# Routed expert results scattered to token order, and their sum moved to GpSimd

## The diff under test

- Each row written to the sorted list carries four float32 values behind its 1024 bytes: its number, its two gates and its first expert. One load brings these of all 80 tiles back, and VectorE makes a gate and a destination row for every place.
- ScalarE applies the gate as it evicts a routed result, in two halves, to one of four buffers. GpSimd scatters each to a table in DRAM ordered by choice and token; unused places go to spare rows.
- The base of batches 6 and 7 (row plus bias) is made before the routed stage and stored with the others.
- In the last stage SyncE loads the base and the two routed halves of each batch, and GpSimd adds them, in the order 6, 5, 7, 0 to 4. Attention and shared results of batches 5 to 7 are added by VectorE on top.
- The attention of batches 5, 6 and 7 starts in units 48, 52 and 56; its projections for batch 5 come at the end of the routed stage; VectorE subtracts the maximum at the end of a unit.

The core of the diff:

```diff
@@ -26,17 +26,18 @@
-S_AT = {0: 2, 1: 7, 2: 12, 3: 17, 4: 22, 5: 49, 6: 54, 7: 59}
+S_AT = {0: 2, 1: 7, 2: 12, 3: 17, 4: 22, 5: 48, 6: 52, 7: 56}
+BASES = (6, 5, 7, 0, 1, 2, 3, 4)
...
-XB_AT = {2: 0, 6: 1, 9: 2, 13: 3, 19: 4, 27: 5}
+XB_AT = {2: 0, 6: 1, 9: 2, 13: 3, 19: 4, 27: 5, 36: 6, 42: 7}
...
-R_SIG, R_BEST, R_HOT, R_PREFIX_AT, R_GROUPS, R_SLOTS, R_GATES, R_TABLE = 12, 13, 14, 16, 16, 18, 20, 21
+R_SIG, R_BEST, R_HOT, R_PREFIX_AT, R_GROUPS, R_SLOTS, R_TABLE, R_ROWS = 12, 13, 14, 16, 16, 18, 21, 43
@@ -93,12 +99,12 @@
-        xs_dram = nc.dram_tensor("rows_by_slot", (NT * P, 2 * D), F16, kind="Internal").ap()
-        ys_dram = nc.dram_tensor("routed_by_slot", (NT * P, D), F32, kind="Internal").ap()
-        y2_dram = nc.dram_tensor("plus_shared", (B_FIRST * L, D), F32, kind="Internal").ap()
+        xs_dram = nc.dram_tensor("rows_by_slot", (NT * P, ROW // 2), F32, kind="Internal").ap()
+        yt_dram = nc.dram_tensor("routed_by_token", (KEPT_ROWS, D), F32, kind="Internal").ap()
+        y2_dram = nc.dram_tensor("plus_shared", (B * L, D), F32, kind="Internal").ap()
-        xs_pairs = xs_dram.rearrange("(r s) d -> r s d", s=2 * P)
-        ys_pairs = ys_dram.rearrange("(r t p) d -> r p t d", p=P, t=2)
+        xs_pairs = xs_dram.bitcast(F16).rearrange("(r s) d -> r s d", s=2 * P)
+        yt_rows = yt_dram[1:1 + 2 * B * L].rearrange("(k b t p) d -> k b p t d", k=2, p=P, t=TB)
@@ -203,7 +215,7 @@
-        ys = [wpart(5120 + i * 512, 512).rearrange("p (t d) -> p t d", t=2) for i in range(2)]
+        ys = [v.rearrange("p (t d) -> p t d", t=2) for v in (wpart(5120, 512), wpart(5632, 512), ga[:, :], gb[:, :])]
@@ -366,49 +375,55 @@
             y2_store(3)
+            sp.wait_ge(s["y2_stored"], 16 * 4)
+            sp.dma_start(acc_of(6), x_rows[6]).then_inc(s["acc_in"], 16)
             for e in (12, 13, 14, 15):
                 sp.wait_ge(scattered[e], 32 * (RAW_TILES[e][1] - RAW_TILES[e][0]))
                 raw(e)
+            sp.dma_start(carried, xs_dram.rearrange("(t p) d -> p t d", p=P)[:, :, D:]).then_inc(s["carried_in"], 16)
+
+            def base_store(b):
+                sp.wait_ge(s["acc_ready"], b + 1)
+                sp.dma_start(y2_rows[b], acc_of(b)).then_inc(s["y2_stored"], 16)
 
             def load_rows(r, q):
                 rows = xs_pairs[r] if isinstance(r, int) else xs_pairs[bass.ds(r, 1)].rearrange("a s d -> (a s) d")
-                sp.dma_start_transpose(r_xT[q].rearrange("p x k s -> p (x k) s"), rows).then_inc(xs_in[q], 16)
-
-            def store_rows(r, q):
-                sp.wait_ge(s["ry_done"], r + 1)
-                sp.dma_start(ys_pairs[r] if isinstance(r, int) else
-                             ys_pairs[bass.ds(r, 1)].rearrange("a p t d -> p (a t) d"), ys[q % 2]).then_inc(s[f"ys_stored{q % 2}"], 16)
-
-            sp.wait_ge(s["y2_stored"], 16 * 4)
+                sp.dma_start_transpose(r_xT[q].rearrange("p x k s -> p (x k) s"), rows[:, 0:2 * D]).then_inc(xs_in[q], 16)
...
+            base_store(6)
+            sp.wait_ge(s["y2_stored"], 16 * 5)
             load_rows(0, 0)
             load_rows(1, 1)
             y2_store(4)
-            sp.wait_ge(s["y2_stored"], 16 * 5)
+            sp.wait_ge(s["y2_stored"], 16 * 6)
+            sp.dma_start(acc_of(7), x_rows[7]).then_inc(s["acc_in"], 16)
+            base_store(7)
+            sp.wait_ge(s["y2_stored"], 16 * 7)
             load_rows(2, 2)
             load_rows(3, 3)
             y2_store(5)
 
-            LAG = 6
-
             def routed(r, q):
                 sp.wait_ge(s["ab_full"], 2 * r - 6)
                 load_rows(r, q)
-                store_rows(r - LAG, (q - LAG) % 4)
...
-            quads(sp, routed, 8, NR)
+
+            quads(sp, routed, 4, NR)
+            sp.wait_ge(s["out0_added"], 16)
             sp.wait_ge(s["ab_full"], 2 * NR)
-            for i in range(2):
-                sp.dma_start(acc[i], x_rows[B_FIRST + i]).then_inc(tail_in[i], 16)
-            for r in range(NR - LAG, NR):
-                store_rows(r, r % 4)
-            sp.wait_ge(s["out0_added"], 16)
-            for b in range(B_FIRST):
-                sp.dma_start(c_y[b], y2_rows[b]).then_inc(base_in[b // 2], 16)
+            for i, b in enumerate(BASES):
+                if b >= B_FIRST:
+                    sp.dma_start(acc_of(b), y2_rows[b]).then_inc(pick_in[i], 16)
+            sp.wait_ge(s["ry_done"], NR)
+            for i, b in enumerate(BASES):
+                if b < B_FIRST:
+                    sp.dma_start(c_y[b], y2_rows[b]).then_inc(pick_in[i], 16)
+            for q in range(4):
+                sp.wait_ge(y_sent[q], 32 * NR // 4)
+            for i, b in enumerate(BASES):
+                if i >= B_FIRST:
+                    sp.wait_ge(s["mixed"], i - B_FIRST + 1)
+                for k in range(2):
+                    sp.dma_start(picked[:, i % B_FIRST, k], yt_rows[k, b]).then_inc(pick_in[i], 16)
@@ -483,32 +501,30 @@
-                                                in_=xn16[:, t, :, :].rearrange("p x d -> p (x d)"),
+                                                in_=rows32[:, t, :],
...
-            pool.wait_ge(s["y2_stored"], 16 * B_FIRST)
+            pool.wait_ge(s["y2_stored"], 16 * B)
             pool.wait_ge(s["out0_ready"], 1)
-            pool.dma_start(y2_dram.rearrange("(b l) d -> b l d", l=L)[:, L - 1, :], out0[0:B_FIRST, :],
+            pool.dma_start(y2_dram.rearrange("(b l) d -> b l d", l=L)[:, L - 1, :], out0[:, :],
                            accum_op=ALU.add).then_inc(s["out0_added"], 16)
 
-            pool.wait_ge(s["ry_done"], NR)
+            pool.wait_ge(s["rows_ready"], 1)
+            for r in range(NR):
+                pool.wait_ge(s["ry_done"], r + 1)
+                for j in range(2):
+                    pool.indirect_dma_start(out=yt_dram, out_offset=bass.IndirectOffsetOnAxis(ap=row_to[:, 2 * r + j:2 * r + j + 1], axis=0),
+                                            in_=ys[r % 4][:, j, :], in_offset=None).then_inc(y_sent[r % 4], 16)
+
             nc.gpsimd.memset(VB, 0.0).then_inc(s["pads_ready"], 1)
-            for i in range(2):
-                pool.wait_ge(tail_in[i], 16)
-                add_bias(acc[i]).then_inc(s["tail_ready"], 1)
-                pool.wait_ge(s["tail_ready"], i + 1)
-                pool.dma_start(acc[i][P - 1:P, TB - 1, :], out0[B_FIRST + i:B_FIRST + i + 1, :],
-                               accum_op=ALU.add).then_inc(tail_out0[i], 16)
-            for par in range(2):
-                pool.wait_ge(s[f"ys_stored{par}"], 16 * (NR // 2))
-            for t in range(NTOK):
-                b = t // TB
-                if b >= B_FIRST and t % TB == 0:
-                    pool.wait_ge(s["mixed"], TB * (b - B_FIRST + 1))
-                for k in range(2):
-                    pool.indirect_dma_start(out=picked[:, b % B_FIRST, k, t % TB, :], out_offset=None, in_=ys_dram,
-                                            in_offset=bass.IndirectOffsetOnAxis(ap=slots[:, k, t:t + 1], axis=0)).then_inc(pick_in[b] if b < B_FIRST else last_picks[t // 2 - B_FIRST * TB // 2], 16)
+            for i, b in enumerate(BASES):
+                pool.wait_ge(pick_in[i], 48)
+                y = sums_to(b).rearrange("p t d -> p (t d)") if b >= A_FIRST else c_y[b].rearrange("p t d -> p (t d)")
+                kept = [picked[:, i % B_FIRST, k].rearrange("p t d -> p (t d)") for k in range(2)]
+                nc.gpsimd.tensor_tensor(y, y, kept[0], ALU.add).then_inc(s["half_mixed"], 1)
+                pool.wait_ge(s["half_mixed"], i + 1)
+                nc.gpsimd.tensor_tensor(y, y, kept[1], ALU.add).then_inc(s["mixed"], 1)
@@ -622,8 +638,8 @@
-                act.dma_start(xs_dram.rearrange("(p a) d -> p a d", p=P),
-                              zero[:, :].bitcast(F16).unsqueeze(1).to_broadcast([P, NT, 2 * D])).then_inc(s["xs_zeroed"], 16)
+                act.dma_start(xs_dram.rearrange("(p a) d -> p (a d)", p=P).rearrange("p (n c) -> p n c", c=208),
+                              zero[:, 0:208].unsqueeze(1).to_broadcast([P, NT * ROW // 416, 208])).then_inc(s["xs_zeroed"], 16)
@@ -702,9 +718,11 @@
             def y_out(r, q, stored=True):
                 act.wait_ge(s["ry_full"], r + 1)
                 if stored:
-                    act.wait_ge(s[f"ys_stored{q % 2}"], (r + (-(q % 2))) * 8)
-                ev.activation(ys[q % 2].rearrange("p t d -> p (t d)"), ps[:, 6 + q % 2, :], ACT.Identity,
-                              scale=der[:, D_RY:D_RY + 1]).then_inc(s["ry_done"], 1)
+                    act.wait_ge(y_sent[q], (r + (-q)) * 8)
+                for j in range(2):
+                    i = ev.activation(ys[q][:, j, :], ps[:, 6 + q % 2, j * D:(j + 1) * D], ACT.Identity,
+                                      scale=row_gate[:, bass.ds(2 * r + j, 1)] if not isinstance(r, int) else row_gate[:, 2 * r + j:2 * r + j + 1])
+                i.then_inc(s["ry_done"], 1)
 
             def routed(r, q, stored=True):
                 r_gated(r)
@@ -715,23 +733,25 @@
```

(150 more changed lines are left out.)

38 lines of the change are left out of this document (11 added, 27 removed).

## The program it belongs to

```python
xn = _layernorm(x, axis=-1)
x = x + _L0_attn_ref(xn, Wq, bq, Wk, bk, Wv, bv, Wo, bo) + _L0_ffn_ref(xn, ...)
# attention: 16 heads of 16; row 0 of a batch attends to all rows, the others in windows
# of 64 rows that start every 128 rows; rows outside a window get only the bias
# experts: one shared SwiGLU (256 -> 1024 -> 256) and 16 routed ones (256 -> 256 -> 256)
scores = jax.nn.sigmoid(x @ router_w)
_, top_idx = jax.lax.top_k(scores + expert_bias, 2)
gates = jnp.sum(jax.nn.one_hot(top_idx, 16) * top_scores[..., None], axis=-2)
for e in range(16):
    routed_out += _swiglu(xf, w1[e], w2[e], w3[e]) * gates[:, e][:, None]
```

## Baseline

| what | value |
|---|---|
| median of three runs | 677.81 us (677.22 to 677.92) |
| the profiled execution | 673.56 us, span 671.3 us |
| TensorE matmul busy | 562.5 us (84%) |
| VectorE busy | 421.1 us (63%) |
| ScalarE busy | 322.6 us (48%) |
| GpSimd busy | 193.3 us (29%) |
| mean granted TensorE clock | 0.944 |
| hardware DMA queue q1 | 89072 packets, 70.80 MB, 36.2% of 16 engines |

### One profiled run, no edit

The page is one execution under the profiler, slowest core; times in us unless marked ns, Lnnn a source line. Parts: engine busy times, 40 slices in busy tenths (PEclk is TensorE's granted clock), DMA queues, the critical chain, the costliest instruction groups (busy, mean ns, idle before and its releaser), DMA issues.

```text
span 671.3 us, 16249 instructions
## 1 busy us (share of the span) xinstructions
PE 562.5 (84%) x6513; PEld 440.8 (66%) x6514; DVE 421.1 (63%) x694; ACT 322.6 (48%) x525; POOL 193.3 (29%) x182
## 2 busy tenths in 40 slices
PE   1487979989799848799989999999999599979670
PEld 1366868868687737578855666666666488868550
DVE  5676885899998847588854333333333146686774
ACT  2556764654444422467744455454554246444410
POOL 4134484010277227720000000000000077777300
PEclk9988997989999988999989999999999699989775
DMA  8699832722153389960205544444441473444314
GB/s 299 239 312 339 167 66 57 234 120 80 41 199 123 126 334 375 331 172 15 49 1 126 126 122 113 125 121 119 119 125 31 141 244 104 135 134 135 87 34 95
DMA packets 106618, 99.30 MB, mean 148 GB/s; under 512 B 62778, under 2 KB 96192, under 8 KB 106560
## 3 DMA queue, kind: packets, MB, share of 16 engines
q1 hardware_dynamic: 89072, 70.80, 36.2%
q0 software_dynamic: 6240, 16.79, 7.7%
q10 hardware_dynamic: 11248, 10.86, 5.2%
HBM read 47.56 MB, written 36.71 MB: 126 GB/s over the span
## 4 chain that ended last, share of the span: by engine, by line
PE 62%; DVE 19%; issue 6%; DMA 5%; ACT 5%; SPq 1%; POOL 0%; DVEq 0%; ACTq 0%
PE ps L1488 16%; PE ps L1320 15%; PE ps L1336 8%; PE ps L1509 8%; DVE arena L782 3%; PE ps L1202 3%; PE ps L1497 3%; DVE softmax_max L789 2%; PE ps L1244 2%; DMA arena<-in_routed_w_dram 2%; PE ps L1233 2%; ACT arena L640 2%; DVE work L837 2%; DVE arena L801 1%; DVE arena L790 1%
## 5 line engine op out<-in xcount | busy, mean ns | idle before, releaser
L1320 PE MATMUL ps<-xn_T,shared_w_high 128*128 128x256 f16 x1024 | 171.6, 282 | 3.4 <-ACT work L578 2.5
L1336 PE MATMUL ps<-shared_w_high,work 128*128 128x256 f16 x512 | 81.8, 285 | 42.8 <-DVE work L848 22.6
L1320 PEld LDWEIGHTS ps<-xn_T,shared_w_high 128*128 128x128 f16 x1024 | 103.2, 101 | 20.1 <-ACT work L578 2.8
L1488 PE MATMUL ps<-arena,work 128*128 x480 | 111.7, 383 | 4.6 <-issue 3.2
L1118 DVE SCALAR_TENSOR_TENSOR work<-ps,w_derived,work 128x256 f32<-128x256 f32 x80 | 38.5, 484 | 107.9 <-ACT work L696 107.9
L1320 PE MATMUL ps<-xn_T,shared_w_low 128*128 128x256 f16 x512 | 101.9, 282 | 0.0
L1336 PEld LDWEIGHTS ps<-shared_w_high,work 128*128 128x128 f16 x512 | 48.8, 101 | 57.1 <-DVE work L848 24.7
L1488 PEld LDWEIGHTS ps<-arena,work 128*128 128x128 f16 x480 | 47.3, 99 | 54.2 <-issue 7.2
L578 ACT ACTIVATE work<-ps,w_inv 128x512 f32<-128x512 f32 x64 | 43.9, 685 | 72.5 <-PE ps L1320 72.1
L832 DVE SCALAR_TENSOR_TENSOR work<-ps,w_derived,work 128x512 f32<-128x512 f32 x64 | 47.8, 747 | 42.4 <-PE ps L1320 24.3
L485 POOL DMA_INDIRECT rows_by_slot<-arena,slots x64 | 64.1, 1002 | 26.1 <-issue 19.0
(11 more groups left out here) (214 smaller groups left out, 864.5 us busy)
## 6 DMA issues: line engine op xcount, KB each, us to landing
arena<-in_routed_w_dram SPq DMA_DIRECT2D x29, 768.0 KB, 6.5
rows_by_slot<-zeros ACTq DMA_DIRECT2D x1, 10240.0 KB, 37.9
routed_by_slot<-work SPq DMA_DIRECT2D x40, 256.0 KB, 2.2
arena<-in_x_by_place_dram SPq DMA_DIRECT2D x8, 512.0 KB, 8.8
work<-in_x_by_place_dram SPq DMA_DIRECT2D x8, 512.0 KB, 4.3
plus_shared<-work SPq DMA_DIRECT2D x6, 512.0 KB, 4.3
arena<-plus_shared SPq DMA_DIRECT2D x6, 512.0 KB, 6.2
out_dram<-arena SPq DMA_DIRECT2D x18, 128.0 KB
```

What stands on the lines that cost most here:

```text
L1320: i = mm(ps[:, bank, jc * 256:(jc + 1) * 256], w12[w][:, i2, k, c * P:(c + 1) * P], xT[:, x, k, at_:at_ + 256], start=(j == 0 and k == 0), ...
L1336: i = mm(ps[:, 7, t * D:(t + 1) * D], s_hh[x][u % 2][:, at_:at_ + P], w3[w][:, 2 * j2 + jc, :], start=(j2 == 0 and j == 0 and jc == 0 and ...
L1488: i = mm(ps[:, j, :], r_xT[q][:, x, k, j * P:(j + 1) * P], weights_at(experts[j], w * EXPERT + k * 2 * RH, 2 * RH), start=(n == 0 and k == ...
```

## A guess before measuring

It took the start of the last stage as bound by a wait, the rest mostly by TensorE. Gains of 6.5 + 8.5 + 11 = 26 us, with 2 us against for the small-piece load, gave 654 us, range 644 to 668.

## Measured

New time over old: 0.9573, so faster.

| | before | after |
|---|---|---|
| median (us) | 677.51 (676.41 to 677.92, 4 runs) | 647.93 (647.49 to 650.36, 4 runs) |
| the profiled execution (us) | 673.56, span 671.3 | 650.36, span 648.5 |
| mean granted TensorE clock | 0.944 | 0.958 |
| TensorE busy (us) | 562.5 | 558.2 |
| VectorE busy (us) | 421.1 | 406.4 |

The ratio is 0.9573 (95% interval 0.9547 to 0.96), which is 29 us (28.9; 29.6 between the medians).

The account below looks back on a forecast made before the run.

Parts of the forecast that it names:

- A wait of TensorE between the routed and the last stage: End of the routed stage: four buffers and GpSimd scatters remove the store wait, batch 5's projections fill the gap; 6 to 7 us.
- 7 to 10 us of idle time from the attention's units, its order and the gated additions taken off VectorE: Last stage: attention four slots earlier, subtraction behind low halves, 64 gated additions off VectorE recover 7 to 10 of 14 us.
- 11 us behind the last shared result: Kernel's end: with sums done beforehand on GpSimd, six stores remain; about 4 of 15.2 us left, 11 saved.
- 2 us lost ahead of the routed stage: Ahead of the first routed pairs: gates return in 10,240 pieces of 16 bytes, 28 us on 16 engines; 2 us taken.
- The sums on GpSimd ready just in time: Last stage: sixteen GpSimd sums take 39 us; batches 6 and 5 ready just before they are wanted at some 555 us.
- The strongest case against: Small-piece load, longer load and store chain, late GpSimd sums hold VectorE and TensorE over 25 us; 682 us; slower: 0.05.

## Looking back

### Why the prediction was right, and where two of its steps missed

The change made the kernel 29 us faster (677.51 to 647.93 us, ratio 0.9573, interval 0.9547 to 0.96), where 24 were forecast (654 us, range 644 to 668). **The main cause is the last stage: TensorE waits far less in it, and its clock no longer falls.** From the last gate and up product of the routed stage to the last shared result the same 1642 matmuls take 110.45 us instead of 136.77: 16.3 us less idle time and 10.0 us less busy time at a mean granted clock of 1.00 instead of 0.90. Most of it comes from when the attention of the last batches runs and in what order: with its old units and order the changed kernel needed 126.72 us for this stretch, 16.3 more. Another 11.4 us go behind the last shared result, and 14.7 us are lost before the routed stage and 0.2 in it; together 22.8 us between the two profiled executions, whose times (673.56 and 650.36 us) lie closer than the medians.

- *A wait of TensorE between the routed and the last stage, forecast at 6 to 7 us.* Right. Before, SyncE issued the last routed stores only after the last gate and up product; ScalarE waited 9.88 us for an output buffer and TensorE 6.97 us behind it. Both waits are gone. With four of the six held-back stores moved earlier in the kernel before, the same stretch took 129.81 us, 7.0 less, and the kernel 666.93 us (ratio 0.9849, interval 0.9772 to 0.9926).
- *7 to 10 us of idle time from the attention's units, its order and the gated additions taken off VectorE.* Right in size: with 7.0 us for the first wait, 9.3 of the 16.3 us are left. (The prediction speaks of four slots; the diff moves the attention by one, two and three units.) With the old units and the subtraction of the maximum ahead of the low halves (the second float16 half of TensorE's operand) the changed kernel took 663.52 us, 16 us more by the ratios, half of it idle time and half a lower clock; with the old units alone 655.95 us, 7 us more. The waits tell which does what. TensorE's wait for the context of the last attention, 4.2 us before, was 4.2 with the old units in either order and 1.6 after. Its waits for a shared result and a low half, 5.6 and 4.3 us before, were 3.8 and 2.2 with nearly all gated additions left out of the kernel before, 3.5 and 2.0 in the changed kernel with the old units and order, and 0.3 and nothing with the old units and the new order. Leaving out the additions made the kernel before 7 us faster, 4.0 of them in this stretch.
- *The clock.* This is the term that the sum lacked. It counted idle time alone; before, the clock was at its lower level (0.50) in the 5.2 us behind the 6.97 us wait, and behind each of the other large waits the mean fell as well; 10.0 us of busy time went with that. The Trainium skill ("TensorE: Matmul & The Clock Gate", "What's actually happening") has just two levels, 1.2 GHz after idling and 2.4 GHz; this case's windows agree, with 0.50 in 346 to 352 us after, and 1.00 in the whole last stage. Taking one wait away does not return the clock by itself: with the first wait alone mended the busy time of the stage fell by 1.0 us.
- *11 us behind the last shared result, as VectorE no longer combines there.* The size was right (11.4 us), the reason only partly, and the sum by luck. It took the 4 us that it expected to be left, counted to the end of the span, from 15.2 us counted to the last store; counted to the same point before had 16.5 us, so its terms give 12.5. What was left was 5.1 us and not 4, which offset most of that. As for the reason: before, 27 stores were still to be issued at that point, at about 0.6 us each, and 15.8 us passed from the start of the first to the end of the last; after, there are six. With the additions there shrunk to 1.15 us the end still took 15.3 us instead of 17.2, and with the new sums on VectorE instead of GpSimd it took 5.98 us instead of 5.84. So what saves the time is that most batches are final, and stored, before the last shared result.
- *2 us lost ahead of the routed stage, from a load of 16-byte pieces.* Wrong in cause and size: 14.7 us between these two traces, 11.5 between the means of all that share their code up to there. That load, priced at 28 us on the engines, had landed 9.9 us after its issue, and no wait of TensorE is put down to it. What stands on the path is VectorE, the busier engine there (14.70 us of the 16 from 330 us on, TensorE 11.05): five operations that fill the carried values (3.0 us at unit 15), eleven that make the table (3.3 us at unit 43), and a weight conversion drawn out by 2.1 us. Behind the table TensorE waited 3.9 us and then ran at a clock of 0.50 for 6 us. With the table made in the routed stage instead, that wait was 1.6 us, the clock stayed at 1.00, and the kernel took 644.95 us (ratio 0.9517, interval 0.946 to 0.9574): about 4 us less, though the interval overlaps that of the change. The five operations and the conversion were not tested alone, and the rest of the drift has no cause shown; 7.6 us in all had come by unit 41 (5.0 to 6.8 in the other traces).
- *The sums on GpSimd ready just in time.* They were done later than forecast (566.4 and 571.6 us for batches 6 and 5, against 555), and nothing waited for them, since their first use was at 579.6 us. With the sums on VectorE in units 51 to 59 the changed kernel took 653.27 us (ratio 0.9628), about 4 us more, with overlapping intervals. That it matters more when the sums are done than on which engine is argued from this and not tested: no run had them late.

The strongest case against, 25 us of new waits and 682 us, had the right place for the loss ahead of the routed stage but the wrong carrier.

So the total came close in part by luck, because two errors offset each other: in these traces 10.0 us of clock not counted, and 12.7 us of loss ahead of the routed stage not seen. The remaining 6 us between the traces (22.8) and the timed runs (29) are not placed; some 3 of them are the late arrival of this one profiled execution at the routed stage.

### What to carry to other kernels

Where TensorE is nearly full, price a wait twice: its idle time, and the stretch at half rate that may follow it; then compare the granted clock of the stage with 1.00 to see what all its waits cost together. For work that is moved forward, look up which engine is the fuller one where it lands: here 3.3 us of small VectorE operations raised a wait of TensorE from 1.6 to 3.9 us and brought its clock down, while nothing waited for ten thousand 16-byte pieces of DMA. At the end of a kernel, count the stores that can't be issued until the last result; here a queue of 27 of them hid most of the arithmetic beside it. And before a few microseconds of a trace are explained, compare it with other traces of the same code: here they differed by up to 3.7 us ahead of the routed stage.

### What the runs showed that was not expected

- A VectorE operation with both inputs in SBUF waited for a GpSimd addition that ran at the same time. The subtraction of 128x512 took 0.68 us alone and 2.83 us when it started 0.06 us behind a GpSimd sum of 2.35 us; a context subtraction took 2.88 us instead of 0.69. Each ended about 0.55 us behind the sum, so it ran when the sum was done. The operation of the same size with an input in PSUM took 0.75 us beside the sums. With the sums on VectorE the subtraction's mean was 0.69 us in the last stage, instead of 1.09. The Trainium skill ("SBUF — State Buffer", "SBUF: two separate sides") calls the port pair that the two engines share an exclusive lock for the whole instruction; the trace agrees, by its 2.83 us. The same happened to the weight conversion at 330 us, three in 4.17 us instead of 2.08.
- The kernel was still no slower with the sums on GpSimd than on VectorE (4 us faster by the ratios, with overlapping intervals): the wait drew out four operations of the last stage by 1.7 to 2.2 us, 8.2 us together, where the sums themselves took 19.6 us on VectorE (1.22 us each).
- 10,240 pieces of 16 bytes landed within 9.9 us, so 9.9 * 16 / 10240 = 15.5 ns for a piece if they were spread evenly over 16 engines, where the queue's mean of 43.7 ns for a packet had been taken for them.
